# Two attention blocks: the product with V in two blocks, q/k parts straight from PSUM, and the row maximum ahead of the reciprocal

## The chip, the cores and the metric

The kernel runs on the 8 cores of one Trainium2 chip. Each core computes one of the 8 images, with no traffic between cores. The metric is the device time in microseconds of the slowest core. The engines of a core are named as in the profile: PE (TensorE matmuls) with PEld (its weight loads), DVE (VectorE), ACT (ScalarE), POOL (GpSimd), and SP (SyncE), which only issues copies here.

## The reference, cut to what matters

Two layers of the same kind follow each other; x is (8, 512, 32, 32), that is 512 channels by 1024 positions per image.

```python
xn = group_norm(x, 32 groups) * scale + bias
q, k, v = Wq @ xn + bq, Wk @ xn + bk, Wv @ xn + bv      # 8 heads of 64 channels
attn = softmax(q^T k / sqrt(64), axis=-1)               # 1024 x 1024 per head
out  = Wp @ concat_heads(attn @ v^T) + bp
x    = x + out
```

All in float32. The kernel reaches that precision by splitting operands: a *high* part in a format that PE multiplies at full rate (fp32r) and a *low* part, the rest. A product is then three matmuls (high x high, high x low, low x high).

## The kernel before, in words

**Tiling.** One layer (`n`) has three stages: group norm and the V projection (`project_parts`, `project_v`), the attention loop, and the output projection (`project_out`). The attention loop has 64 steps `g`, one for a block of 128 queries of one head (8 heads, 8 blocks each), and 3 further steps that drain it (`LAG = 3`). Four steps make a *period*: 512 queries, for which one product with V is done.

**One block's way.** `scores(g)` (L920) writes 128 x 1024 scores to half of `ps_s`, which holds two blocks. DVE's `row_max` (L719) takes the negated maximum; ACT's `exp` (L526) writes `probs` and the row sum; DVE's `row_inverse` (L725) inverts the sum; POOL's `normalise` (L375) multiplies. POOL's `split_pair` (L387, L390) makes the two half-precision parts of the first 256 columns, which SP transposes by a copy into `pair_t` (`flip_pair`, L305). The other 768 columns are transposed by PE three steps later (`transpose`, L937, two banks of `ps_t`); ACT's `probs_high` (L537) and DVE's `probs_low` (L731) write their parts, `probs_t` and `probs_t_low`. `probs_v(k)` (L956 to L971) is the product with V of period k, one accumulation in `ps_pv`: six matmuls of `probs_t`, two of `pair_t`, then the low parts in half-width matmuls. ACT's `copy_out` (L548), DVE's `out_sum` (L754), ACT's `out_high` (L557) and POOL's `split_out` (L415) bring the head's output into the form that the output projection reads.

**q and k of later heads** are projected inside the loop, three matmuls a step (`project_qk`, L857, a unit `i` is half a head's q and k). ACT's `qk_out` (L482) copies the unit with bias and scale to `qk_full`, `qk_high` (L493) rounds that to the high part, POOL's `qk_low` (L402) subtracts, and SP copies both parts to where `scores` reads them (`put_qk`, L270 and L274). Weights for later heads are loaded by SP and split by ACT (`weight_high`, L459) and DVE (`weight_low`, L743); the first unit of each layer by POOL (L359).

**What sets the order.** Nothing is scheduled automatically. Each engine runs its instructions in the order in which its block of code is written, and semaphores hold it until its inputs are there. The place of each piece in the loop stands in tables of step numbers: `COPY_AT`, `SUM_AT`, `SPLIT_OUT_AT`, `SPLIT_AT`, `OUT_PIECE_AT` and the function `qk_piece`. In the step of DVE the order is

```python
probs_low(g - LAG, 0); probs_low(g - LAG, 1)
if g in SUM_AT: out_sum(SUM_AT[g])
if 1 <= g <= G and not exp_early(g - 1): row_inverse(g - 1)
if g < G: row_max(g)
```

so `row_max(g)` stands behind `row_inverse(g - 1)`, except in the one step of a period for which `exp_early` holds. On PE, `probs_v(k)` stands at the end of step 4k+6, and `probs_high` of the next period's first block waits for it (`s_pv`), since there is one `probs_t`.

## Time and profile before

| | |
|---|---|
| device time, 3 runs | median 545.4 us (545.4 to 546.52) |
| the profiled execution | 544.47 us, span of its slowest core 542.5 us |
| busy, share of the span | PE 504.6 us (93%), PEld 374.7 (69%), POOL 407.8 (75%), DVE 382.7 (71%), ACT 382.5 (70%) |
| chain that ended last, by engine | PE 48%, POOL 23%, DVE 13%, ACT 7%, issue 5%, DMA 2% |
| granted TensorE clock, mean | 0.997 of full speed |

How to read it: the share of an engine is an average over all three stages; the loop of each layer takes some 217 of the 542.5 us. Matmuls are pipelined and their ends are modelled, so the duration of a PE row is no rate: the distance from one start to the next is. The chain of waits follows the last instruction back to what released it; that four engines share it says that the work hands over between them rather than that one of them runs alone.

### The profile page before, as it was taken

To read this page: it belongs to the slowest core of one execution; us is meant where nothing else is said; L and a number is where in the kernel's file an instruction comes from. 1 tells how busy PE (TensorE), PEld (TensorE's weight loads), DVE (VectorE), ACT (ScalarE), POOL (GpSimd) and SP (SyncE) were. 2 spreads that over 40 slices of the span, in tenths; PEclk is the share of its full clock that TensorE was granted. 3 is DMA by queue.
4 is the path that set the end of the run, shared out by engine and by line. 5 is a ranking of instruction groups with operands and counts; after the bars stand their busy time and mean duration, and the time that the engine had idled before them with its cause. 6 is when DMAs were issued, how large, how long until landed. Compare 5 with 4: busy or idle time off the path is not lost.

```text
span 542.5 us, 8506 instructions; the slowest of 8 cores (538.8 to 542.5 us)
## 1 busy us (share of the span) xinstructions
PE 504.6 (93%) x2656; PEld 374.7 (69%) x2656; DVE 382.7 (71%) x692; ACT 382.5 (70%) x721; POOL 407.8 (75%) x490
## 2 busy tenths in 40 slices
PE   1999899999999999999989989999999999999997
PEld 1777677767666767677668867776766666676675
DVE  3844777777777777886483377777777787778743
ACT  2366788788878888876224587888888878888730
POOL 1654978888888888888353377888888888888830
PEclk9999999999999999999989999999999999999999
DMA  7044747556565765631000747655575565455214
GB/s 235 28 84 131 128 100 123 108 122 126 123 121 114 126 122 119 121 60 39 11 0 14 201 87 118 103 121 100 119 133 103 112 106 100 97 98 97 48 29 148
DMA packets 91292, 55.26 MB, mean 102 GB/s; under 512 B 73072, under 2 KB 73200, under 8 KB 91248
## 3 DMA queue, kind: packets, MB, share of 16 engines
q1 hardware_dynamic: 90816, 54.29, 49.8%
q8 instruction: 22, 0.36, 0.3%
q10 hardware_dynamic: 432, 0.42, 0.3%
q14 instruction: 22, 0.18, 0.1%
HBM read 10.65 MB, written 2.10 MB: 23 GB/s over the span
## 4 chain that ended last, share of the span: by engine, by line
PE 48%; POOL 23%; DVE 13%; ACT 7%; issue 5%; DMA 2%; POOLq 0%; SPq 0%; ACTq 0%
POOL probs L375 8%; PE ps_s L920 8%; PE ps_t L937 8%; PE ps_qk L857 6%; PE ps_s L1010 5%; POOL pair L390 5%; PE ps_pv L956 5%; PE ps_s L868 4%; DVE probs_t_low L731 4%; PE ps_s L896 3%; POOL pair L387 3%; DVE neg_max L719 3%; PE ps_pv L967 3%; ACT probs L526 3%; POOL va L415 3%
## 5 line engine op out<-in xcount | busy, mean ns | idle before, releaser
L526 ACT ACTIVATE probs<-ps_s,neg_max 128x1024 f32<-128x1024 f32 x128 | 143.1, 1118 | 51.5 <-DVE neg_max L719 50.1
L375 POOL TENSOR_SCALAR probs<-probs,row_inv 128x1024 f32<-128x1024 f32 x128 | 144.3, 1127 | 34.6 <-DVE row_inv L725 25.8
L719 DVE TENSOR_REDUCE neg_max<-ps_s 128x1 f32<-128x1024 f32 x128 | 154.5, 1207 | 0.0
L920 PE MATMUL ps_s<-k_lh,q_parts 128*128 128x512 f32 x512 | 149.4, 413 | 4.5 <-issue 4.0
L731 DVE TENSOR_TENSOR probs_t_low<-ps_t,probs_t 128x384 f16<-128x384 f32 x256 | 130.2, 550 | 17.8 <-ACT probs_t L537 15.1
L537 ACT ACTIVATE probs_t<-ps_t 128x384 fp32r<-128x384 f32 x256 | 111.2, 488 | 26.4 <-PE ps_t L937 25.3
L937 PE MATMUL ps_t<-cst,probs 128*128 128x128 f32 x768 | 109.5, 278 | 11.9 <-DVE probs_t_low L731 10.9
L937 PEld LDWEIGHTS ps_t<-cst,probs 128*128 128x128 f32 x768 | 86.2, 140 | 48.1 <-issue 31.9
L920 PEld LDWEIGHTS ps_s<-k_lh,q_parts 128*128 128x128 f32 x512 | 86.9, 189 | 20.0 <-issue 7.1
L857 PE MATMUL ps_qk<-xn,wqk 128*128 128x512 f32 x336 | 95.0, 393 | 0.0
L390 POOL TENSOR_TENSOR pair<-probs,pair 128x256 f16<-128x256 f32 x128 | 86.5, 676 | 10.7
L725 DVE RECIPROCAL row_inv<-row_sum 128x1 f32<-128x1 f32 x128 | 20.9, 163 | 78.6 <-ACT probs L526 78.0
L857 PEld LDWEIGHTS ps_qk<-xn,wqk 128*128 128x128 f32 x336 | 62.9, 188 | 14.7 <-ACT qk_full L482 0.6
L387 POOL TENSOR_SCALAR pair<-probs 128x256 f16<-128x256 f32 x128 | 58.9, 460 | 11.2
L415 POOL TENSOR_TENSOR va<-head_out,va 64x512 fp32r<-64x512 f32 x32 | 40.7, 1273 | 17.5 <-ACT va L557 15.2
L956 PE MATMUL ps_pv<-probs_t,va 128*128 128x512 f32 x192 | 49.1, 391 | 0.0
L402 POOL TENSOR_TENSOR qk_part<-qk_full,qk_part 128x512 fp32r<-128x512 f32 x32 | 40.8, 1276 | 8.1 <-ACT qk_part L493 6.2
L956 PEld LDWEIGHTS ps_pv<-probs_t,va 128*128 128x128 f32 x192 | 35.9, 188 | 8.5 <-issue 0.6
L1010 PE MATMUL ps_s<-va,wvp 128*128 128x512 f32 x150 | 38.3, 401 | 1.3 <-POOL va L415 1.0
L451 ACT ACTIVATE xn<-xin,g_shift,g_scale 128x512 fp32r<-128x512 f32 x16 | 12.2, 807 | 30.6 <-DVE g_shift L648 30.6
L1010 PEld LDWEIGHTS ps_s<-va,wvp 128*128 128x128 f32 x150 | 27.0, 188 | 8.9 <-POOL va L415 1.8
L548 ACT ACTIVATE head_half<-ps_pv,par 64x512 f32<-64x512 f32 x32 | 22.0, 687 | 9.8 <-PE ps_pv L971 9.1
(72 smaller groups left out, 520.8 us busy)
## 6 DMA issues: line engine op xcount, KB each, us to landing
k_lh<-qk_part SPq DMA_DIRECT2D x64, 128.0 KB, 2.3
q_parts<-qk_part SPq DMA_DIRECT2D x32, 256.0 KB, 3.1
q_parts<-qk_part SPq DMA_DIRECT2D x64, 128.0 KB, 3.2
raw<-weights SPq DMA_DIRECT2D x31, 256.0 KB, 2.9
pair_t<-pair SPq DMA_TRANSPOSE x128, 2.5
out<-xin SPq DMA_DIRECT2D x8, 256.0 KB, 2.1
xin<-x SPq DMA_DIRECT2D x3, 512.0 KB, 9.8
xin<-x SPq DMA_DIRECT2D x2, 256.0 KB, 5.5
```

The lines of the kernel that those rows point to most:

```text
L375: nc.gpsimd.tensor_scalar(probs[:, s, :], probs[:, s, :], row_inv[:, g % 4:g % 4 + 1], PROB_SCALE, ALU.mult, ALU.mult).then_inc(s_norm, 1)
L387: nc.gpsimd.tensor_scalar(pair[:, s, 0, :], probs[:, s, 0:CD], 1.0, 1.0, ALU.mult, ALU.mult).then_inc(s_pone, 1)
L390: nc.gpsimd.tensor_tensor(pair[:, s, 1, :], probs[:, s, 0:CD], pair[:, s, 0, :], ALU.subtract).then_inc(s_ptwo, 1)
L526: nc.scalar.activation(probs[:, g % LAG, :].rearrange("p (b n) -> p b n", b=2), ps_s[:, b:b + 2, :], ACT.Exp, bias=neg_max[:, g % 4:g % 4 ...
L537: nc.scalar.activation(probs_t[:, KB * b:KB * b + KB, q:q + P], ps_t[:, b, 0:P * KB].rearrange("p (k q) -> p k q", k=KB), ACT.Copy).then_i ...
L719: nc.vector.reduce_max(neg_max[:, g % 4:g % 4 + 1], ps_s[:, b:b + 2, :], AX.XY, negate=True).then_inc(s_max, 1)
L731: nc.vector.tensor_tensor(probs_t_low[:, KB * b:KB * b + KB, q:q + P], ps_t[:, b, 0:P * KB].rearrange("p (k q) -> p k q", k=KB), probs_t[: ...
L857: last = nc.tensor.matmul(ps_qk[:, :], wqk[:, h % 2, w, P * (j % CT):P * (j % CT) + P], xn[:, v, j % CT, HALF * k:HALF * k + HALF], start= ...
L920: last = nc.tensor.matmul(ps_s[:, b + k, :], q_parts[:, w, s, P * qt:P * qt + P], k_lh[:, s, HALF * k:HALF * k + HALF], start=w == 0, stop ...
L937: last = nc.tensor.transpose(ps_t[:, b, P * k:P * k + P], probs[:, g % LAG, P * c:P * c + P], ident)
L956: nc.tensor.matmul(ps_pv[:, :], v_view[:, h, kt, :], probs_t[:, kt, :], start=kt == 0, stop=False)
L1010: mm = nc.tensor.matmul(bank, wvp[:, o, w, P * ct:P * ct + P], a_view[:, ct, v, HALF * k:HALF * k + HALF], start=i in firsts, stop=i in lasts)
```

## The change

The product with V is cut into two functions. `probs_v_low(k)` takes what needs the low parts and the transposed pair, and opens the accumulation; it stands at the end of step 4k+8. `probs_v_high(k)` takes the six wide matmuls, closes the accumulation and stands at the end of step 4k+10. `probs_t` and `probs_t_low` get two buffers, so `probs_high` waits for the product of two periods ago. `flip_pair` waits for the new semaphore `s_pvlow`.

The q/k matmuls come six at a time, in the steps 4m+3 and 4m+1 (`QK_PIECE`, `QK_FROM`). `qk_full` and `qk_out` go: ACT's `qk_high` reads the PSUM bank with the bias, and `qk_low` is now DVE's, from the same bank. The scale that `qk_out` applied moves into the q half of the weights, so `weight_high` and `weight_low` of a q/k unit are two instructions of half the size each. The first weight split of each layer goes from POOL to DVE. SP's `put_qk` moves from the second to the first step of a period, ahead of that step's `flip_pair`.

On DVE `row_max(g)` stands ahead of `row_inverse(g - 1)` in every step, and `exp_early` goes; `qk_low` and `out_sum` stand at the head of a step. On ACT `copy_out` stands at the head of a step and `out_high` at its end. Besides, `g_neg_scale` now shares the tile of `g_dev`, and the scratch for descriptors of POOL's queue is set to 1024.

On PE, from one product to the next in the middle of a layer, before: `ps_t` are the transposes, `ps_s` the scores, `ps_qk` the q/k matmuls, `ps_pv` the product with V.

```order
L937 MATMUL ps_t<-cst,probs 128x128 x6
L920 MATMUL ps_s<-k_lh,q_parts 128x512 x4
L857 MATMUL ps_qk<-xn,wqk 128x512 x3
L956 MATMUL ps_pv<-probs_t,va 128x512 x6
L961 MATMUL ps_pv<-pair_t,v_two 128x512 x2
L967 MATMUL ps_pv<-probs_t_low,v_short 64x512 x6
L969 MATMUL ps_pv<-pair_t,v_third 64x512
L971 MATMUL ps_pv<-pair_t,v_two 64x512
L969 MATMUL ps_pv<-pair_t,v_third 64x512
L971 MATMUL ps_pv<-pair_t,v_two 64x512
L937 MATMUL ps_t<-cst,probs 128x128 x6
```

All 18 matmuls of the product stand in one step, and each step has three q/k matmuls. The same place on PE now, from a low block to the wide one:

```order
L956 MATMUL ps_pv<-probs_t_low,v_short 64x512 x6
L962 MATMUL ps_pv<-pair_t,v_third 64x512
L964 MATMUL ps_pv<-pair_t,v_two 64x512
L962 MATMUL ps_pv<-pair_t,v_third 64x512
L964 MATMUL ps_pv<-pair_t,v_two 64x512
L967 MATMUL ps_pv<-pair_t,v_two 128x512 x2
L937 MATMUL ps_t<-cst,probs 128x128 x6
L920 MATMUL ps_s<-k_lh,q_parts 128x512 x4
L857 MATMUL ps_qk<-xn,wqk 128x512 x6
L937 MATMUL ps_t<-cst,probs 128x128 x6
L920 MATMUL ps_s<-k_lh,q_parts 128x512 x4
L977 MATMUL ps_pv<-probs_t,va 128x512 x6
```

The low block, the six q/k matmuls and the wide block now stand in three steps one after the other. On DVE in the loop before, over one period (`neg_max` is the row maximum, `row_inv` the reciprocal, `head_out` is `out_sum`, `wqk` a weight split):

```order
L731 TENSOR_TENSOR probs_t_low<-ps_t,probs_t 128x3x128 x2
L754 SCALAR_TENSOR_TENSOR head_out<-ps_pv,head_half 64x512
L725 RECIPROCAL row_inv<-row_sum 128x1
L719 TENSOR_REDUCE neg_max<-ps_s 128x1
L743 TENSOR_TENSOR wqk<-raw,wqk 128x512
L731 TENSOR_TENSOR probs_t_low<-ps_t,probs_t 128x3x128 x2
L725 RECIPROCAL row_inv<-row_sum 128x1
L719 TENSOR_REDUCE neg_max<-ps_s 128x1
L731 TENSOR_TENSOR probs_t_low<-ps_t,probs_t 128x3x128 x2
L725 RECIPROCAL row_inv<-row_sum 128x1
L719 TENSOR_REDUCE neg_max<-ps_s 128x1
```

And now, from the end of a step with a weight split on:

```order
L655 SCALAR_TENSOR_TENSOR wqk<-raw,wqk 128x4x64
L657 TENSOR_TENSOR wqk<-raw,wqk 128x4x64
L730 TENSOR_TENSOR probs_t_low<-ps_t,probs_t 128x3x128 x2
L718 TENSOR_REDUCE neg_max<-ps_s 128x1
L724 RECIPROCAL row_inv<-row_sum 128x1
L738 SCALAR_TENSOR_TENSOR qk_part<-ps_qk,qk_shift,qk_part 128x512
L730 TENSOR_TENSOR probs_t_low<-ps_t,probs_t 128x3x128 x2
L718 TENSOR_REDUCE neg_max<-ps_s 128x1
L724 RECIPROCAL row_inv<-row_sum 128x1
L749 SCALAR_TENSOR_TENSOR head_out<-ps_pv,head_half 64x512
L730 TENSOR_TENSOR probs_t_low<-ps_t,probs_t 128x3x128 x2
L718 TENSOR_REDUCE neg_max<-ps_s 128x1
```

The reciprocal follows the maximum, `qk_low` (L738) is new on DVE, and weight split, `qk_low` and `out_sum` stand in different steps, where two of them stood in one. The diff, cut to its core:

```diff
+QK_PIECE = 6
+QK_FROM = (-1, 1)
+QK_PUT = 0
...
-COPY_AT = {4 * k + 7: k for k in range(NG - 1)}
-SUM_AT = {4 * k + 8: k for k in range(NG - 1)}
-SPLIT_OUT_AT = {4 * k + (9 if k < NG - 2 else 8): k for k in range(NG - 1)}
+PV_LOW_AT = {4 * k + 8: k for k in range(NG - 1)}
+PV_HIGH_AT = {4 * k + 10: k for k in range(NG - 2)} | {G: NG - 2}
+COPY_AT = {g + 1: k for g, k in PV_HIGH_AT.items()}
+SPLIT_OUT_AT = {g + 1: k for g, k in COPY_AT.items()}
...
-OUT_PIECE_AT = {55: (0, 0), 56: (0, 1), 57: (0, 2), 59: (1, 0), 60: (1, 1), 61: (1, 2)}
-PARTIAL_AT = 58
+OUT_PIECE_AT = {55: (0, 0), 57: (0, 1), 58: (0, 2), 61: (1, 0), 62: (1, 1), 63: (1, 2)}
+PARTIAL_AT = 59
...
-        probs_t = sb("probs_t", [P, KP, HALF], F32R)
-        probs_t_low = sb("probs_t_low", [P, KP, HALF], F16)
+        probs_t = sb("probs_t", [P, 2, KP, HALF], F32R)
+        probs_t_low = sb("probs_t_low", [P, 2, KP, HALF], F16)
...
-            i, lo = 2 + (g + 2) // 4, PIECE * ((g + 2) % 4)
-            return (i, lo, lo + PIECE) if i < 2 * HEADS else None
-        def exp_early(g):
-            return 6 <= g < G and g % 4 == 2
+            for piece, since in enumerate(QK_FROM):
+                i = 2 + (g - since) // 4
+                if (g - since) % 4 == 0 and 2 <= i < 2 * HEADS:
+                    return i, QK_PIECE * piece, QK_PIECE * piece + QK_PIECE
...
-                    sp.wait_ge(s_pv, NG * n + k - 1)
+                    sp.wait_ge(s_pvlow, NG * n + k - 1)
...
-                    i = g // 4 + 2
-                    if g % 4 == 1 and i < 2 * HEADS:
+                    i = (g - QK_PUT) // 4 + 2
+                    if g % 4 == QK_PUT % 4 and 2 <= i < 2 * HEADS:
...
-                qk_low(0)
-                v_last(0)
-                v_last(1)
-                qk_low(1)
-                weight_low(n, 0)
+                for t in range(KD):
+                    v_last(t)
                 for g in range(G + LAG):
...
-                nc.scalar.activation(unit_parts(i)[:, 0, :], raw[:, s, :], ACT.Copy).then_inc(s_whigh, 1)
+                high = unit_parts(i)[:, 0, :]
+                if USES[i][0] == "qk":
+                    nc.scalar.activation(q_or_k(high, 0), q_or_k(raw[:, s, :], 0), ACT.Copy, scale=SCALE)
+                    nc.scalar.activation(q_or_k(high, 1), q_or_k(raw[:, s, :], 1), ACT.Copy).then_inc(s_whigh, 1)
+                else:
+                    nc.scalar.activation(high, raw[:, s, :], ACT.Copy).then_inc(s_whigh, 1)
...
-                def qk_out(i):
+                def qk_high(i):
                     act.wait_ge(s_qk, 16 * n + i + 1)
-                    if i:
-                        act.wait_ge(s_qklow, 16 * n + i)
-                    nc.scalar.activation(qk_full[:, :], qk_bank(i), ACT.Identity, bias=qk_shift[:, n, i // 2:i // 2 + 1],
-                                         scale=qk_scale[:, :]).then_inc(s_qkfull, 1)
-                def qk_high(i):
-                    act.wait_ge(s_qkfull, 16 * n + i + 1)
                     if i:
                         s, k, count = (i - 1) // 2 % 2, (i - 1) % 2, HEADS // 2 * n + (i - 1) // 4 + 1
                         act.wait_ge(s_kput[s][k], K_PUTS * count)
                         act.wait_ge(s_qput[s][k], Q_PUTS * count)
-                    nc.scalar.activation(qk_part[:, 0, :], qk_full[:, :], ACT.Copy).then_inc(s_qkhigh, 1)
+                    nc.scalar.activation(qk_part[:, 0, :], qk_bank(i), ACT.Identity,
+                                         bias=qk_shift[:, n, i // 2:i // 2 + 1]).then_inc(s_qkhigh, 1)
...
-                    if g % 4 == 0 and b == 0 and g:
-                        act.wait_ge(s_pv, NG * n + g // 4)
+                    if g % 4 == 0 and b == 0 and NG * n + g // 4 >= 2:
+                        act.wait_ge(s_pv, NG * n + g // 4 - 1)
...
+                    if g in COPY_AT:
+                        copy_out(COPY_AT[g])
                     if g >= LAG:
                         probs_high(g - LAG, 0)
                         probs_high(g - LAG, 1)
-                    if qk_piece(g - 1) and qk_piece(g - 1)[2] == 3 * CT:
-                        qk_high(qk_piece(g - 1)[0])
-                    if 1 <= g <= G and not exp_early(g - 1):
+                    if 1 <= g <= G:
                         exp(g - 1)
                     if qk_piece(g) and qk_piece(g)[2] == 3 * CT:
-                        qk_out(qk_piece(g)[0])
+                        qk_high(qk_piece(g)[0])
                     if g in COPY_AT:
-                        copy_out(COPY_AT[g])
-                    if exp_early(g):
-                        exp(g)
-                    if g in SUM_AT:
-                        out_high(SUM_AT[g])
+                        out_high(COPY_AT[g])
...
+            def weight_low(n, i):
+                dve.wait_ge(s_whigh, units_done(n, i))
+                if i == 0:
+                    dve.wait_ge(s_wlow, units_done(n - 1, UNITS - 1))
+                raw_i, high, low = raw[:, i % RAW, :], unit_parts(i)[:, 0, :].bitcast(F32), unit_parts(i)[:, 1, :]
+                if USES[i][0] == "qk":
+                    nc.vector.scalar_tensor_tensor(q_or_k(low, 0), q_or_k(raw_i, 0), SCALE, q_or_k(high, 0), ALU.mult,
+                                                   ALU.subtract)
+                    nc.vector.tensor_tensor(q_or_k(low, 1), q_or_k(raw_i, 1), q_or_k(high, 1), ALU.subtract).then_inc(s_wlow, 1)
+                else:
+                    nc.vector.tensor_tensor(low, raw_i, high, ALU.subtract).then_inc(s_wlow, 1)
...
+                def qk_low(i):
+                    dve.wait_ge(s_qkhigh, 16 * n + i + 1)
+                    nc.vector.scalar_tensor_tensor(qk_part[:, 1, :], qk_bank(i), qk_shift[:, n, i // 2:i // 2 + 1],
+                                                   qk_part[:, 0, :].bitcast(F32), ALU.add, ALU.subtract).then_inc(s_qklow, 1)
...
+                qk_low(0)
                 for t in range(KD):
                     v_minus_one(t)
-                for t in range(KD, QT):
+                for t in range(KD, 4):
                     v_low(t)
+                qk_low(1)
+                for t in range(max(4, KD), QT):
+                    v_low(t)
+                weight_low(n, 0)
                 for g in range(G + LAG):
+                    if qk_piece(g - 1) and qk_piece(g - 1)[2] == 3 * CT:
+                        qk_low(qk_piece(g - 1)[0])
+                    if g in COPY_AT:
+                        out_sum(COPY_AT[g])
                     if g >= LAG:
                         probs_low(g - LAG, 0)
                         probs_low(g - LAG, 1)
-                    if g in SUM_AT:
-                        out_sum(SUM_AT[g])
-                    if 1 <= g <= G and not exp_early(g - 1):
-                        row_inverse(g - 1)
                     if g < G:
                         row_max(g)
-                    if exp_early(g):
-                        row_inverse(g)
+                    if 1 <= g <= G:
+                        row_inverse(g - 1)
                     if g in SPLIT_AT and (n < N - 1 or SPLIT_AT[g] < FIRST_NEXT):
-                        weight_low(SPLIT_AT[g])
+                        weight_low(n, SPLIT_AT[g])
...
-                def probs_v(k):
+                def probs_v_low(k):
                     h = k // 2
                     if k == 0:
...
                     else:
                         pe.wait_ge(s_osum, NG * n + k)
-                    for b in range(2):
-                        pe.wait_ge(s_phigh, 2 * G * n + 8 * k + 7 + b)
-                        for kt in range(KB * b, KB * b + KB):
-                            nc.tensor.matmul(ps_pv[:, :], v_view[:, h, kt, :], probs_t[:, kt, :], start=kt == 0, stop=False)
-                    for j in range(4):
-                        pe.wait_ge(s_pair[j], 16 * (NG * n + k + 1))
-                    for kt in range(KD):
-                        nc.tensor.matmul(ps_pv[:, :], v_two[:, h, kt, :], pair_t[:, k % 2, kt, :], start=False, stop=False)
                     pe.wait_ge(s_plow, 2 * G * n + 8 * k + 8)
                     for kt in range(KP):
                         r = slice(CH * (kt % 2), CH * (kt % 2) + CH)
-                        nc.tensor.matmul(ps_pv[r, :], v_short[:, h, kt, :], probs_t_low[:, kt, :], start=False, stop=False)
+                        nc.tensor.matmul(ps_pv[r, :], v_short[:, h, kt, :], probs_t_low[:, k % 2, kt, :], start=kt < 2,
+                                         stop=False)
+                    for j in range(4):
+                        pe.wait_ge(s_pair[j], 16 * (NG * n + k + 1))
                     for kt in range(KD):
                         nc.tensor.matmul(ps_pv[0:CH, :], v_third[:, h, kt, :], pair_t[:, k % 2, kt, :], start=False,
-                                         stop=kt == KD - 1)
-                        last = nc.tensor.matmul(ps_pv[CH:P, :], v_two[:, h, kt, 0:CH], pair_t[:, k % 2, KD + kt, :],
-                                                start=False, stop=kt == KD - 1)
+                                         stop=False)
+                        nc.tensor.matmul(ps_pv[CH:P, :], v_two[:, h, kt, 0:CH], pair_t[:, k % 2, KD + kt, :], start=False,
+                                         stop=False)
+                    for kt in range(KD):
+                        last = nc.tensor.matmul(ps_pv[:, :], v_two[:, h, kt, :], pair_t[:, k % 2, kt, :], start=False,
+                                                stop=False)
+                    last.then_inc(s_pvlow, 1)
+                def probs_v_high(k):
+                    h = k // 2
+                    pe.wait_ge(s_phigh, 2 * G * n + 8 * k + 8)
+                    for kt in range(KP):
+                        last = nc.tensor.matmul(ps_pv[:, :], v_view[:, h, kt, :], probs_t[:, k % 2, kt, :], start=False,
+                                                stop=kt == KP - 1)
                     last.then_inc(s_pv, 1)
...
-                    if g >= 6 and g % 4 == 2:
-                        probs_v((g - 6) // 4)
+                    if g in PV_LOW_AT:
+                        probs_v_low(PV_LOW_AT[g])
+                    if g in PV_HIGH_AT:
+                        probs_v_high(PV_HIGH_AT[g])
+                probs_v_low(NG - 1)
+                probs_v_high(NG - 1)
```

## Rows read from the trace of the kernel before

**Rows 1.** Windows, layer 0, twelve periods; columns: us, busy time (instructions), granted clock, DMA.
```profile
67.12:224.36 157.24, 150.69 (x840) 110.72 (x838) 123.44 (x214) 128.99 (x250) 137.83 (x167) 1.00 0.61 118
```

**Rows 2.** Page part 5: busy, mean ns | idle before, releaser.
```profile
L526 ACT ACTIVATE probs<-ps_s,neg_max 128x1024 f32<-128x1024 f32 x128 | 143.1, 1118 | 51.5 <-DVE neg_max L719 50.1
...
L719 DVE TENSOR_REDUCE neg_max<-ps_s 128x1 f32<-128x1024 f32 x128 | 154.5, 1207 | 0.0
...
L731 DVE TENSOR_TENSOR probs_t_low<-ps_t,probs_t 128x384 f16<-128x384 f32 x256 | 130.2, 550 | 17.8 <-ACT probs_t L537 15.1
L537 ACT ACTIVATE probs_t<-ps_t 128x384 fp32r<-128x384 f32 x256 | 111.2, 488 | 26.4 <-PE ps_t L937 25.3
L937 PE MATMUL ps_t<-cst,probs 128*128 128x128 f32 x768 | 109.5, 278 | 11.9 <-DVE probs_t_low L731 10.9
...
L920 PEld LDWEIGHTS ps_s<-k_lh,q_parts 128*128 128x128 f32 x512 | 86.9, 189 | 20.0 <-issue 7.1
...
L725 DVE RECIPROCAL row_inv<-row_sum 128x1 f32<-128x1 f32 x128 | 20.9, 163 | 78.6 <-ACT probs L526 78.0
```

**Rows 3.** Timeline of PE, one period: start, duration, instruction.
```profile
67.12 0.87 PE L937 MATMUL ps_t<-cst,probs 128*128 128x128 f32 x6
...
72.19 0.82 PE L937 MATMUL ps_t<-cst,probs 128*128 128x128 f32 x6
72.76 1.17 PE L920 MATMUL ps_s<-k_lh,q_parts 128*128 128x512 f32 x4
73.76 0.85 PE L857 MATMUL ps_qk<-xn,wqk 128*128 128x512 f32 x3
74.45 0.82 PE L937 MATMUL ps_t<-cst,probs 128*128 128x128 f32 x6
...
76.73 1.52 PE L956 MATMUL ps_pv<-probs_t,va 128*128 128x512 f32 x6
78.09 0.60 PE L961 MATMUL ps_pv<-pair_t,v_two 128*128 128x512 f16 x2
...
79.83 0.87 PE L937 MATMUL ps_t<-cst,probs 128*128 128x128 f32 x6
```

**Rows 4.** Timeline of POOL, later period.
```profile
108.72 1.13 POOL L375 TENSOR_SCALAR probs<-probs,row_inv 128x1024 f32<-128x1024 f32 x1
109.94 0.41 POOL L387 TENSOR_SCALAR pair<-probs 128x256 f16<-128x256 f32 x1
...
111.20 1.13 POOL L375 TENSOR_SCALAR probs<-probs,row_inv 128x1024 f32<-128x1024 f32 x1
112.41 0.71 POOL L387 TENSOR_SCALAR pair<-probs 128x256 f16<-128x256 f32 x1
...
116.69 1.28 POOL L415 TENSOR_TENSOR va<-head_out,va 64x512 fp32r<-64x512 f32 x1
118.04 1.27 POOL L402 TENSOR_TENSOR qk_part<-qk_full,qk_part 128x512 fp32r<-128x512 f32 x1
```

**Rows 5.** Timeline of DVE, same period.
```profile
112.11 0.75 DVE L743 TENSOR_TENSOR wqk<-raw,wqk 128x512 fp32r<-128x512 f32 x1
```

**Rows 6.** Timeline of PE, marks of the two loops.
```profile
224.36 0.87 PE L937 MATMUL ps_t<-cst,probs 128*128 128x128 f32 x6
...
262.61 0.98 PE L1010 MATMUL ps_s<-va,wvp 128*128 128x512 f32 x3
...
330.23 0.87 PE L937 MATMUL ps_t<-cst,probs 128*128 128x128 f32 x6
...
486.93 0.87 PE L937 MATMUL ps_t<-cst,probs 128*128 128x128 f32 x6
...
526.04 0.98 PE L1010 MATMUL ps_s<-va,wvp 128*128 128x512 f32 x3
```

**Rows 7.** Groups by shape: busy, mean ns | idle before.
```profile
L482 ACT ACTIVATE qk_full<-ps_qk,qk_shift,qk_scale 128x512 f32<-128x512 f32 x30 | 23.3, 778 | 3.5 <-PE ps_qk L896 2.9 <-PE ps_qk L857 0.6
...
L761 DVE SCALAR_TENSOR_TENSOR xin<-ps_s,par,xin 128x512 f32<-128x512 f32 x14 | 10.2, 745 | 18.2 <-PE ps_s L1010 18.2
```

More of the change, by code:

```diff
@@ L242, in unit_parts, with q_or_k @@
             return wqk[:, at % 2] if kind == "qk" else wvp[:, at]
+        def q_or_k(unit, s):
+            return unit.rearrange("p (c s m) -> p c s m", s=2, c=CT)[:, :, s, :]
         def units_done(n, i):
@@ L430, in _ @@
                     if g in SPLIT_OUT_AT:
-                        split_out(SPLIT_OUT_AT[g], s_ptwo, G * n + g)
+                        split_out(SPLIT_OUT_AT[g], s_ptwo, G * n + min(g, G))
                 split_out(NG - 1, s_ptwo, G * n + G)
```

47 lines of the change are left out of this document (14 added, 33 removed).

## The prediction

> **What bounds the kernel now.** I read the page first, then PE's timeline of one period, then those of POOL and DVE beside it, then the marks that measure stretches. A step g is one block of 128 queries of one head; four steps are a period, and there are 16 periods in each of two layers.
>
> PE is busy for 150.69 of 157.24 us in twelve periods of layer 0, at a granted clock of 1.00 [rows 1]. Its real floor is read from starts, since the ends are modelled. When nothing is late, six transposes T take 0.57 us (72.19 to 72.76), four score matmuls S 1.00, three q/k matmuls Q 0.69, and the product with V 3.10 (76.73 to 79.83), of which the six wide matmuls come first with 1.36 and the rest takes 1.74 [rows 3]. A period is 4 x (0.57 + 1.00 + 0.69) + 3.10 = 12.14; with T at 0.63 after the product, 12.2. Measured from mark to mark, twelve periods last 157.24 us (67.12 to 224.36) and 156.70 us (330.23 to 486.93), so 13.10 and 13.06 each [rows 3, 6]. The room is 0.9 us a period.
>
> That room reads larger than the busy share would allow: 157.24 - 150.69 is only 6.55 us idle per layer, while twelve times 0.9 is 10.8. Six transposes count as 0.82 busy although the next work starts after 0.57 [rows 3]. The Trainium skill says the same of such tracks (Perfetto Trace Analysis, section Identifying the Most-Contended Engine): the matmul track is no measure of distance to the limit, weight-load time is a better one. By the busy share as it stands the loops could give back 13 us at most, by the starts 21; the trace bears out the page, and I go by the starts.
>
> What spends the room: PE's work is uneven. Three steps of a period hold 2.26 us and the fourth 5.4. In the three short ones the others cannot follow. POOL needs 2.48 a step (108.72 to 111.20), 1.35 for L415 and about 1.37 for qk_low (L402), 12.6 in all; it runs almost without a gap [rows 4]. DVE waits 78.0 us at 92 reciprocals for the exponential, with the next row maximum queued behind; ACT waits 50.1 us for row maxima; T waits 10.9 us for probs_low, and S 7.1 us in the weight-load track with no releaser shown, 14 times, the number of head changes, so I take it for the q/k copies [rows 2].
>
> **The change, part by part.**
>
> Product in two blocks. No matmul is added. The low block (1.74) goes to step 4m, the wide one (1.36) to 4m+2, six q/k matmuls (1.38) to 4m+1 and 4m+3. Steps become 3.31, 2.95, 2.93 and 2.95 us. The second buffer of probs_t lets ACT write the next period's probabilities while the product of the last is still due; without it this order would stall.
>
> q/k parts from PSUM. POOL loses L402 (1.27 per period): its need falls to 11.3. ACT loses one of two activations, the other reads PSUM at about 0.78 [rows 7]. DVE gains one scalar_tensor_tensor with one PSUM operand; nearest row L761, 0.745 [rows 7]. DVE's busy time goes from 123.44/12 = 10.3 [rows 1] to 11.0. One weight split ahead of each layer's loop also comes to DVE, and each q/k weight split is two instructions of half size on ACT and DVE. Not shown in the trace: between no extra and twice the 0.75 of L743 [rows 5]; I take 0.2 extra, as half the data goes through each.
>
> Port. POOL's first pair instruction took 0.71 instead of 0.41 while DVE ran L743 [rows 4, 5]. The Trainium skill has a rule for it (SBUF — State Buffer, section on the shared port pair): a DVE instruction with two SBUF inputs and a GpSimd instruction that reads SBUF exclude each other, the later one waits in full; the trace agrees, 0.3 us. The new qk_low reads PSUM and one SBUF tensor, like probs_low, beside which POOL keeps 0.41. The weight split still has two SBUF inputs and now starts after the reciprocal that releases POOL's normalisation (1.13), so DVE may be the one that waits, up to 1.1 us in three of four periods. That is the second rival's price below.
>
> Row maximum before the reciprocal. Today row_max(g) waits behind reciprocal(g-1), hence behind exp(g-1): a chain of 1.21 + 1.12 + 0.16 plus handoffs, 2.6 us per step, over the 2.26 of a short step. Afterwards row_max(g) waits for S(g) alone. The cost is that reciprocal(g-1), and POOL's normalisation behind it, start up to 1.2 us later.
>
> Does the rest fit into 12.14? By hand over a period, t = 0 at the start of step 4m+2, 0.1 us per handoff, pairs of probs_high 0.85 and probs_low 1.0, exp 1.2, row_max 1.2 [rows 2]. ACT qk_high to 0.85; DVE qk_low to 1.7, probs_low to 2.7, row_max(4m+2) to 3.9, reciprocal 4.05; ACT probs_high to 1.7, exp(4m+1) to 2.9; S(4m+3) wants it at 3.5. Step 4m+3 starts at 2.93: copy_out, which waits for the wide block, to 3.75; out_sum 4.7; probs_low 5.7; row_max 6.9; exp(4m+2) to 5.8, wanted at 6.45. Step 4m+4 at 5.88: its T needs the first half of probs_low at 5.2 and the second, for its second half, at 5.7 against 6.2. Normalisation of 4m+1 is done at 5.3 against 5.88. DVE: probs_low 8.0, row_max 9.2, weight split 10.2. Step 4m+5 at 9.19: probs_low 11.2, row_max 12.4; ACT is done with exp(4m+4) at 11.65. At 12.14 the pattern repeats with DVE at 0.4 and its next input, qk_low's, at 0.95. So nothing is late, but margins are 0.5 to 0.7 us at three places. Per period the bounds are 12.2 (PE floor) and 13.1 (as many waits as now); I take 12.35, near the floor since each release above comes before its need.
>
> SP. The q/k copies are issued before the transposed pair of step 4m instead of behind it. They wait for qk_low at 1.7, the pair of 4m is ready near 3.5, that of 4m-1 before 0; neither queues behind the other for long. K is then needed at 6.45; second issue at 2.4 and a copy of 2 to 4 us, so up to 0.3 us may stay of the present 0.5 per head.
>
> Ends. From the last mark to the first output matmul after the product: 38.25 and 39.11 us [rows 6]. PE's work there is 12 T, 9 S, 18 output matmuls in threes, three groups of nine at 0.23, three products: 6.8 + 9.0 + 4.1 + 6.2 + 9.3 = 35.5. Of 2.8 and 3.6 us of waits, the chain through the reciprocal makes a good part; I take half, 3.2 in all. The loop start I leave at 0, between 1 us lost per layer (qk_low and a weight split now stand on DVE before the first maximum) and 1 us won (the chain breaks there too). The normalisation, V projection and output stages keep their instructions.
>
> Sum: 157.24 + 156.70 - 24 x 12.35 = 17.5; ends 3.2; together 20.7. The profiled execution took 544.47 us, span 542.5; so 523.8. The median of the runs is 545.4, 0.9 above, giving 524.7; I say 524.
>
> **Rivals.**
>
> PE alone sets the pace: 12.2 a period and all waits of the ends gone, 313.94 - 292.8 + 6.4 = 27.5: 518. For it: the hand run shows no late release. Against: 0.5 us margins and several handoffs a step.
>
> DVE becomes the bound: need 11.0, plus the wait for the exclusive port (up to 1.1 in three of four periods) and for copy_out and qk_high, about 0.9: 12.75. Then 313.94 - 306 + 1.6 = 9.5: 536. Against: row_max no longer idles behind exp.
>
> Slower: normalisation comes too late. The ring T, S(g), row_max(g), reciprocal(g-1), normalisation, T(g-1) spans two steps: 0.57 + 1.00 + 1.2 + 0.16 + 1.13 plus five handoffs = 4.6, well under 6. If POOL is each time still in the pair split (1.3), 5.9; with split_out (1.35) too, 7.2. Two such halves are 13.1, and the port wait makes 13.4: 24 x 0.32 - 1.6 = 6 lost, 551. It decides once reciprocals find POOL busy in every step, that is if the reciprocal comes over 0.6 us later than in the hand run. Against: POOL's need fell to 11.3.
>
> The change without effect: POOL's relief is real and PE's order changes, so only an unseen wait of 0.7 us a period would do it.
>
> **Numbers.** Forecast (520 to 529) 0.50, PE alone (below 520) 0.22, DVE bound (529 to 541) 0.18, no effect 0.04, slower 0.06. Runs of this kernel tell a difference over 0.2% (1.1 us) from none. Faster 0.90, same 0.04, slower 0.06. The range 515 to 535 leaves out the far end of the first rival and the upper half of the second.
>
> **What would show it.** Right: DVE's wait for exp at the reciprocal falls from 78 to under 20 us; POOL's busy time falls by about 41 us; marks of T twelve periods apart at 146 to 150 us; waits of ACT at copy_out for the wide block without a wait of PE after them. Wrong: T waiting for POOL's normalisation or for probs_low in most periods, L-rows of weight splits over 1 us, or S waiting after each head change for longer than today. A mark distance over 153 us would make the forecast wrong.

## The result, and the profile after

The changed kernel takes 526.05 us (median of four runs, 525.55 to 526.36) against 545.4 (544.84 to 546.52): a ratio of 0.964 with a 95% interval of 0.9625 to 0.966, 19.35 us less. The forecast was 524. Its profiled execution took 525.55 us, with a span of 523.6. A few executions of the kernels below, in which the cores of one die had a lower granted clock and the time was 4 to 9% longer, are left out of all times.

The same stretch as in [rows 1], twelve periods of layer 0 from T of step 7 to T of step 55; columns as there (PE, PEld, DVE, ACT, POOL):

```profile
65.91:212.14 146.23, 146.23 (x840) 113.02 (x841) 128.76 (x233) 122.86 (x244) 123.73 (x156) 1.00 0.63 128
```

157.24 became 146.23 with the same 840 matmuls, and PE's busy time now fills it. DVE went from 123.44 to 128.76, POOL from 137.83 to 123.73. The granted clock is 1.00 as before, so none of this is clock. In the page's part 4 (the chain that ended last, by engine) PE's share rose from 48% to 70%:

```profile
PE 70%; POOL 14%; issue 7%; DVE 4%; ACT 3%; DMA 1%; POOLq 0%; SPq 0%; DVEq 0%; ACTq 0%
```

The groups that answer [rows 2] (busy, mean ns | idle time before, with its releaser), from the page and the views by line of ACT, DVE and PEld:

```profile
L518 ACT ACTIVATE probs<-ps_s,neg_max 128x1024 f32<-128x1024 f32 x128 | 143.5, 1121 | 6.4 <-DVE neg_max L718 5.2
...
L730 DVE TENSOR_TENSOR probs_t_low<-ps_t,probs_t 128x384 f16<-128x384 f32 x256 | 130.2, 549 | 26.4 <-ACT probs_t L529 25.1
L738 DVE SCALAR_TENSOR_TENSOR qk_part<-ps_qk,qk_shift,qk_part 128x512 fp32r<-128x512 f32 x30 | 22.5, 751 | 19.0 <-ACT qk_part L484 19.0
...
L724 DVE RECIPROCAL row_inv<-row_sum 128x1 f32<-128x1 f32 x128 | 19.4, 152 | 0.9 <-ACT probs L518 0.9
...
L937 PE MATMUL ps_t<-cst,probs 128*128 128x128 f32 x768 | 105.7, 273 | 4.2 <-POOL probs L380 2.7
L920 PEld LDWEIGHTS ps_s<-k_lh,q_parts 128*128 128x128 f32 x512 | 87.0, 189 | 12.3 <-issue 1.5
```

DVE's wait at the reciprocal fell from 78.0 to 0.9 us, ACT's wait for row maxima from 50.1 to 5.2, the unnamed wait of S from 7.1 to 1.5, and PE's own idle time ahead of T from 11.9 to 4.2. The first two are large numbers; the experiments show which of them were worth anything.

PE over the start of a steady period (start, duration, instruction, compare [rows 3]):

```profile
157.53 0.82 PE L937 MATMUL ps_t<-cst,probs 128*128 128x128 f32 x6
158.10 1.17 PE L920 MATMUL ps_s<-k_lh,q_parts 128*128 128x512 f32 x4
159.10 1.54 PE L857 MATMUL ps_qk<-xn,wqk 128*128 128x512 f32 x6
160.48 0.82 PE L937 MATMUL ps_t<-cst,probs 128*128 128x128 f32 x6
161.05 1.17 PE L920 MATMUL ps_s<-k_lh,q_parts 128*128 128x512 f32 x4
162.06 1.54 PE L977 MATMUL ps_pv<-probs_t,va 128*128 128x512 f32 x6
163.43 0.82 PE L937 MATMUL ps_t<-cst,probs 128*128 128x128 f32 x6
```

Starts follow each other by 0.57, 1.00 and 1.38, with no bracket of a wait behind a row: that is the floor that the prediction worked out from starts. From one low block to the next it is 12.17 to 12.19 us, period after period (155.88, 168.07, 180.24).

Stage by stage, between starts on PE's timeline, in us (the profiled executions; both ends of the change are 18.9 apart there):

| stretch | before | after | change |
|---|---|---|---|
| start to first S, layer 0 | 45.96 | 47.52 | +1.6 |
| first S to T of step 7, layers 0 and 1 | 21.16, 21.14 | 18.39, 18.40 | +0.3, +0.4 * |
| twelve periods | 157.24, 156.70 | 146.23, 146.82 | -11.0, -9.9 |
| T of step 55 to the first output matmul after the product | 38.25, 39.11 | 41.83, 41.81 | +0.5, -0.4 * |
| that matmul to layer 1's first S; to the end | 46.48, 16.51 | 46.37, 16.23 | -0.1, -0.3 |

\* One product (3.1 us of PE's work) left the first of these stretches and came to the last; it is taken out. The whole gain is in the periods. The 1.6 us ahead of the first S vary from core to core; as a mean over all cores the first S came 1.0 us later, and the first matmul, which waits for the input, 0.3.

A new wait stands at each loop's start. PE, layer 0, the bracket naming idle time and its releaser:

```profile
47.52 1.07 PE L920 MATMUL ps_s<-k_lh,q_parts 128*128 128x512 f32 x4
50.25 1.65 PE L857 MATMUL ps_qk<-xn,wqk 128*128 128x512 f32 x6 [1.66 <-DVE wqk L657]
```

DVE at the same place:

```profile
48.83 0.69 DVE L711 TENSOR_TENSOR va<-ps_s,va 128x512 fp32r<-128x512 f32 x1 [2.03 <-ACT va L504]
49.44 0.42 DVE L655 SCALAR_TENSOR_TENSOR wqk<-raw,wqk 128x256 fp32r<-128x256 f32 x1
49.77 0.42 DVE L657 TENSOR_TENSOR wqk<-raw,wqk 128x256 fp32r<-128x256 f32 x1
```

The first weight split, which came from POOL, stands behind the last V split in DVE's queue; DVE is idle 2.03 us ahead of that, and PE waits 1.66 us for the split, in each layer (the second stands at 303.07).

### The profile page after: what moved, and what is told of

Read it like the earlier page. It is cut to its first block, busy times and chain, and to the rows that moved or that the text cites. A ratio compares the mean times of both kernels' runs of the same rounds, so it can differ in the third digit from the quotient of the medians.

```text
span 523.6 us, 8474 instructions; the slowest of 8 cores (519.3 to 523.6 us)
## 1 busy us (share of the span) xinstructions
PE 494.4 (94%) x2656; PEld 379.1 (72%) x2656; DVE 396.3 (76%) x742; ACT 363.5 (69%) x705; POOL 365.5 (70%) x456
## 4 chain that ended last, share of the span: by engine, by line
PE 70%; POOL 14%; issue 7%; DVE 4%; ACT 3%; DMA 1%; POOLq 0%; SPq 0%; DVEq 0%; ACTq 0%
PE ps_s L920 17%; PE ps_qk L857 13%; PE ps_t L937 12%; PE ps_pv L977 7%; POOL probs L380 6%; PE ps_pv L956 4%; PE ps_s L1016 4%; PE ps_s L896 3%; POOL pair L395 3%; PE ps_pv L967 3%; PE ps_pv L962 2%; PE ps_s L868 2%; POOL pair L392 2%; POOL va L414 1%; DMA xin<-x 1%
## 5 line engine op out<-in xcount | busy, mean ns | idle before, releaser
L380 POOL TENSOR_SCALAR probs<-probs,row_inv 128x1024 f32<-128x1024 f32 x128 | 151.7, 1185 | 64.8 <-DVE row_inv L724 58.2
L730 DVE TENSOR_TENSOR probs_t_low<-ps_t,probs_t 128x384 f16<-128x384 f32 x256 | 130.2, 549 | 26.4 <-ACT probs_t L529 25.1
L937 PEld LDWEIGHTS ps_t<-cst,probs 128*128 128x128 f32 x768 | 90.3, 140 | 26.9 <-POOL probs L380 8.0
L937 PE MATMUL ps_t<-cst,probs 128*128 128x128 f32 x768 | 105.7, 273 | 4.2 <-POOL probs L380 2.7
L857 PE MATMUL ps_qk<-xn,wqk 128*128 128x512 f32 x336 | 86.3, 392 | 3.3 <-DVE wqk L657 3.3
L392 POOL TENSOR_SCALAR pair<-probs 128x256 f16<-128x256 f32 x128 | 51.7, 404 | 12.4 <-DMA pair_t<-pair 1.3
L414 POOL TENSOR_TENSOR va<-head_out,va 64x512 fp32r<-64x512 f32 x32 | 41.0, 1282 | 21.0 <-ACT va L549 18.8
L540 ACT ACTIVATE head_half<-ps_pv,par 64x512 f32<-64x512 f32 x32 | 21.9, 683 | 32.1 <-PE ps_pv L977 32.1
L484 ACT ACTIVATE qk_part<-ps_qk,qk_shift 128x512 fp32r<-128x512 f32 x30 | 20.6, 687 | 23.5 <-PE ps_qk L857 19.9
L738 DVE SCALAR_TENSOR_TENSOR qk_part<-ps_qk,qk_shift,qk_part 128x512 fp32r<-128x512 f32 x30 | 22.5, 751 | 19.0 <-ACT qk_part L484 19.0
L749 DVE SCALAR_TENSOR_TENSOR head_out<-ps_pv,head_half 64x512 f32<-64x512 f32 x32 | 21.9, 683 | 17.0 <-POOL va L414 9.1
L445 ACT ACTIVATE xn<-xin,g_shift,g_scale 128x512 fp32r<-128x512 f32 x16 | 12.2, 806 | 31.6 <-DVE g_shift L634 31.6
```

Source lines behind the costliest of these rows:

```text
L380: nc.gpsimd.tensor_scalar(probs[:, s, :], probs[:, s, :], row_inv[:, g % 4:g % 4 + 1], PROB_SCALE, ALU.mult, ALU.mult).then_inc(s_norm, 1)
L392: nc.gpsimd.tensor_scalar(pair[:, s, 0, :], probs[:, s, 0:CD], 1.0, 1.0, ALU.mult, ALU.mult).then_inc(s_pone, 1)
L730: nc.vector.tensor_tensor(probs_t_low[:, g // 4 % 2, KB * b:KB * b + KB, q:q + P], ps_t[:, b, 0:P * KB].rearrange("p (k q) -> p k q", k=KB ...
L857: last = nc.tensor.matmul(ps_qk[:, :], wqk[:, h % 2, w, P * (j % CT):P * (j % CT) + P], xn[:, v, j % CT, HALF * k:HALF * k + HALF], start= ...
L937: last = nc.tensor.transpose(ps_t[:, b, P * k:P * k + P], probs[:, g % LAG, P * c:P * c + P], ident)
```

## The experiments

All are compared with the kernel before in the same sessions (medians 545.3 to 546.2). The period is a twelfth of the distance between the same two T marks in layer 0.

| kernel | us | ratio to before, interval | period |
|---|---|---|---|
| before | 545.4 | 1 | 13.10 |
| after | 526.05 | 0.964 (0.9625 to 0.966) | 12.19 |
| undo_order | 525.7 | 0.9645 (0.963 to 0.966) | 12.18 |
| max_first_only | 560.0 | 1.029 (1.026 to 1.033) | 13.61 |
| pool_plus | 555.5 | 1.019 (1.0165 to 1.021) | 13.04 |
| parts_only | 570.1 | 1.045 (1.0405 to 1.049) | 13.98 |
| one_place | 559.3 | 1.027 (1.025 to 1.028) | 13.57 |
| together_copy_later | 565.9 | 1.038 (1.036 to 1.039) | 13.86 |
| together_recip_first | 567.1 | 1.039 (1.036 to 1.0415) | 13.87 |
| threes | 540.6 | 0.991 (0.989 to 0.9925) | 12.78 |
| dve_plus | 535.5 | 0.9805 (0.979 to 0.982) | 12.42 |
| weight_early | 520.8 | 0.955 (0.953 to 0.958) | 12.19 |
| sum_late | 521.7 | 0.955 (0.9535 to 0.9565) | 12.30 |

**Row maximum ahead of the reciprocal.** Taken out of the changed kernel (undo_order, whose lines these are), and done alone to the old one (max_first_only, the opposite move):

```diff
-                    if g < G:
-                        row_max(g)
                     if 1 <= g <= G:
                         row_inverse(g - 1)
+                    if g < G:
+                        row_max(g)
```

> The changed kernel with the reciprocal ahead of the row maximum again on DVE, in every step; all else as changed. Theory A (even steps on PE and the relief of POOL give the time): a step now has 2.95 us of PE work, and the chain maximum, exponential, reciprocal takes 2.6, so it still fits: a period of 12.2 to 12.5 instead of 12.17, 526 to 533 us. Theory B (the chain through the reciprocal was what cost the time): the wait of DVE at the reciprocal comes back with some 70 us, the period goes to 12.8 or more, 540 us or above.

The time did not change. DVE's wait for the exponential came back as 39.2 us and cost nothing in the periods (12.18 us): with PE's steps at 2.93 us or more the prediction's chain of 2.6 us fits anyhow. At the ends two effects cancel: without the new order the stretch from the first S to T of step 7 is 0.9 us longer in each layer (19.28 us), and the one behind T of step 55 is 0.5 and 0.8 shorter (41.35 and 40.97).

> The kernel before with one edit: row maximum ahead of the reciprocal on DVE. Theory A: POOL (12.63 a period) and the long PE step stay, so at best 12.75 a period instead of 13.08: 537 to 545 us. Theory B: most of the gain, under 533 us. The rival of the prediction (normalisation comes too late): over 547 us.

15 us slower, beyond what theory A foresaw; the rival's number held. From POOL's timeline of this kernel:

```profile
153.81 0.41 POOL L387 TENSOR_SCALAR pair<-probs 128x256 f16<-128x256 f32 x1
154.30 0.68 POOL L390 TENSOR_TENSOR pair<-probs,pair 128x256 f16<-128x256 f32 x1
155.76 1.61 POOL L375 TENSOR_SCALAR probs<-probs,row_inv 128x1024 f32<-128x1024 f32 x1 [0.79 <-DVE row_inv L725]
```

And from DVE's, beside it:

```profile
154.37 1.23 DVE L719 TENSOR_REDUCE neg_max<-ps_s 128x1 f32<-128x1024 f32 x1
155.51 0.15 DVE L725 RECIPROCAL row_inv<-row_sum 128x1 f32<-128x1 f32 x1
155.69 0.69 DVE L743 TENSOR_TENSOR wvp<-raw,wvp 128x512 fp32r<-128x512 f32 x1
```

The reciprocal comes after the maximum, and POOL, which the old kernel keeps nearly full, stands 0.79 us for it and then 0.5 more beside DVE's split; PE later waits 16.5 us for normalisations (22 times), and S waits 10.1 us with no releaser named (4.0 in the kernel before). So the order alone is a loss, and in the changed kernel it is neither gain nor loss.

**POOL's relief.** Taken back by making the subtraction of `split_out` twice (pool_plus), and given alone to the old schedule (parts_only).

```diff
+                    nc.gpsimd.tensor_tensor(a_view[r, h // 2, 1, cols], head_out[r, :], ..., ALU.subtract).then_inc(s_twice, 1)
+                    pool.wait_ge(s_twice, NG * n + k + 1)
```

> The changed kernel with POOL's subtraction in split_out made twice, 1.35 us more of POOL per period, as much as the q/k subtraction that the change took from it. POOL's need is then 12.6 us a period, over PE's 12.17. Theory A: the relief of POOL was needed, period 12.6 to 12.75: 24 x 0.43 to 0.58 = 10 to 14 us more, 536 to 540 us. Theory B (POOL only follows the others): 526 to 529 us.

Worse than either said: the period is back at 13.0. POOL around the doubled subtraction:

```profile
162.36 1.58 POOL L381 TENSOR_SCALAR probs<-probs,row_inv 128x1024 f32<-128x1024 f32 x1 [0.29 <-DVE row_inv L728]
...
165.26 1.28 POOL L415 TENSOR_TENSOR va<-head_out,va 64x512 fp32r<-64x512 f32 x1
166.62 1.29 POOL L418 TENSOR_TENSOR va<-head_out,va 64x512 fp32r<-64x512 f32 x1
168.01 1.12 POOL L381 TENSOR_SCALAR probs<-probs,row_inv 128x1024 f32<-128x1024 f32 x1
```

L418 is the added one. From 156.5 to 169.7, over a whole period, 0.29 us is the only wait of POOL that its timeline shows; another 0.46 it loses when the normalisation runs beside DVE's split. POOL leads the chain with 63%, and T waits 19.8 us for normalisations. In the periods even steps on PE are worth nothing while POOL needs 13 us. What makes this kernel 10 us slower than the one before lies behind the periods: with the one product taken out, the stretches behind T of step 55 are 3.9 and 3.0 us longer than there and the output stages 1.2 and 2.6, where the added subtraction stands ahead of the output projection (PE waits 6.6 us for L418).

```diff
-QK_PIECE = 6
+QK_PIECE = 3
...
-PV_LOW_AT = {4 * k + 8: k for k in range(NG - 1)}
-PV_HIGH_AT = {4 * k + 10: k for k in range(NG - 2)} | {G: NG - 2}
+PV_HIGH_AT = {4 * k + 6: k for k in range(NG - 1)}
...
+                    if 1 <= g <= G and not exp_early(g - 1):
+                        row_inverse(g - 1)
```

> The kernel before with the q/k parts straight from PSUM alone (and two buffers of the probabilities): the product in one step and wide block first, the q/k matmuls in threes, the early exponential and the reciprocal ahead of the row maximum all as before. POOL needs 11.3 us a period instead of 12.6, DVE 11.0 instead of 10.3; PE's steps are 2.26, 2.26, 2.26 and 5.4. Theory A (POOL was the bound of the old period and its relief is most of the gain): period 12.2 to 12.6, 524 to 534. Theory B (relief and even steps are needed together; pool_plus has shown that the even steps without relief give nothing): period 12.8 or more, 540 to 550.

24 us slower than before, so theory A falls, and B's number was far too low. In this schedule relieving POOL alone harms. A new wait, for `qk_part`, shows in PE's timeline, and between two of its rows one of T:

```profile
150.50 0.93 PE L864 MATMUL ps_qk<-xn,wqk 128*128 128x512 f32 x3 [0.50 <-DVE qk_part L743]
...
162.16 0.92 PE L944 MATMUL ps_t<-cst,probs 128*128 128x128 f32 x6 [0.74 <-DVE probs_t_low L735]
...
164.70 0.50 PE L864 MATMUL ps_qk<-xn,wqk 128*128 128x512 f32 x1 [0.69 <-DVE qk_part L743]
```

In threes the next unit's matmuls follow in the very next step, and the bank `ps_qk` is now free only when DVE has read it too, where before one copy by ACT freed it (15.9 us of waits on PE, 26 times; T's wait for `probs_low` went from 10.9 to 17.4). In sixes a step without q/k matmuls lies between. The run changes several things together, so it prices the whole schedule, not this wait alone, and it is no clean test of the relief. Counted from start to start, 8.6 of the 10.5 us that layer 0's twelve periods lost stand between S and the q/k matmuls; without them the period would be some 13.3 us, an estimate, and still no gain.

**Even steps.** The product in one step (one_place), the same with the copy of the head's output a step later (together_copy_later) and with the old DVE order (together_recip_first); and the product in two blocks but q/k in threes (threes).

```diff
-PV_HIGH_AT = {4 * k + 10: k for k in range(NG - 2)} | {G: NG - 2}
+PV_HIGH_AT = {4 * k + 8: k for k in range(NG - 1)}
...
-COPY_AT = {g + 1: k for g, k in PV_HIGH_AT.items()}
+COPY_AT = {min(g + 2, G + 1): k for g, k in PV_HIGH_AT.items()}
```

The first pair of lines is one_place; together_copy_later has both.

> The changed kernel with both blocks of the product with V in the same step 4k+8, as one piece of 3.1 us; two buffers, order on DVE and everything else as changed. Theory A (even steps matter): steps of 4.7, 2.95, 1.57 and 2.95 us of PE work; the step of 1.57 can't be followed by POOL (2.48) and the ring of maximum and exponential, so 0.4 to 0.9 us a period come back: 536 to 547 us. Theory B (the order on DVE gave it): no loss, within 2 us of 526. A middle result would mean that engines catch up in the long step, as two score blocks are buffered.

> The changed kernel with both product blocks at the end of step 4k+8, as in one_place, but the copy of the head's output (and the sum and the split behind it) another step later, so that ACT and DVE no longer stand at the head of a step waiting for the product. PE's steps are then 4.67, 2.95, 1.57 and 2.95 us long, with the same sum. Theory A (uneven PE steps cost by themselves, since the short ones are too short for the others): 540 to 556, periods of 12.8 or more. Theory B (one_place lost by the engines standing at the product): within 4 us of the changed kernel, 522 to 530, period under 12.35.

> together_copy_later with the reciprocal ahead of the row maximum as before. Theory A (with uneven steps POOL's normalisation is the late one, so an earlier reciprocal helps; max_first_only lost 15 us by the same mechanism): at least 5 us faster than together_copy_later. Theory B (the old chain exp, reciprocal, maximum costs in short steps, as the prediction had it): slower than together_copy_later by 5 or more. Neither: within 3 us.

All three are slower than the kernel before, one_place by more than expected. DVE's order made no difference here either. The step without q/k matmuls is now 1.57 us. In one_place ACT and DVE stand at the product (ACT 1.89 us idle at `copy_out`, DVE 1.72 at `out_sum`), and in layer 0's twelve periods T waits 11.0 us for `probs_low` (12 times) and T's weight loads 16.7 for normalisations (13 times). Moving the copy later was to take that stop away, and the time got worse; but in together_copy_later DVE's timeline has `qk_low` and `out_sum` in one step, ahead of `probs_low`:

```profile
161.06 0.75 DVE L738 SCALAR_TENSOR_TENSOR qk_part<-ps_qk,qk_shift,qk_part 128x512 fp32r<-128x512 f32 x1 [0.62 <-ACT qk_part L484]
161.84 0.69 DVE L749 SCALAR_TENSOR_TENSOR head_out<-ps_pv,head_half 64x512 f32<-64x512 f32 x1
162.56 1.02 DVE L730 TENSOR_TENSOR probs_t_low<-ps_t,probs_t 128x384 f16<-128x384 f32 x2
```

The next T, due at 161.7, starts at 163.26 ([1.38 <-DVE probs_t_low L730]). So a later copy is no clean undoing: it moves `out_sum` into the step of `qk_low`. That unequal steps cost is shown for this order of ACT and DVE; whether the short step costs by itself, or because `copy_out` and `out_sum` at the head of a step wait for the whole product, stays open.

> The changed kernel with the q/k matmuls in threes in every step, as before, product still in two blocks. PE's steps are 4.0, 2.26, 3.62 and 2.26 us. Theory A (even steps are what counts): 529 to 540. Theory B (with the product split and POOL relieved there is slack enough): within 2 us of the changed kernel, 524 to 528.

540.6, just past the edge of what theory A gave: q/k in sixes in place of threes is worth 0.6 us a period, most of the gain. Not all of that is evenness. Counted from start to start, of the 7.1 us that layer 0's twelve periods lost 3.1 stand between T and S, and 2.5 between S and the q/k matmuls, where the bank of parts_only is waited for (1.6 us with DVE's `qk_low` named on PE, in the whole run). ACT's timeline:

```profile
157.80 0.69 ACT L540 ACTIVATE head_half<-ps_pv,par 64x512 f32<-64x512 f32 x1 [1.36 <-PE ps_pv L977]
```

POOL's, a few microseconds on:

```profile
161.56 1.12 POOL L380 TENSOR_SCALAR probs<-probs,row_inv 128x1024 f32<-128x1024 f32 x1 [1.44 <-DVE row_inv L724]
```

`copy_out` stands at the head of ACT's step and waits 1.36 us for the wide block (0.41 in the changed kernel); the exponential, the reciprocal and the normalisation behind it come late, and POOL idles 1.44 us. How that reaches PE in the gaps of 0.1 to 0.25 us of the next step is argued, not shown.

**How near DVE is.** `qk_low` made twice (dve_plus), 0.75 us a period:

```diff
+                    nc.vector.scalar_tensor_tensor(qk_part[:, 1, :], qk_bank(i), ..., ALU.add, ALU.subtract).then_inc(s_twice, 1)
+                    dve.wait_ge(s_twice, 16 * n + i + 1)
```

> The changed kernel with qk_low done twice on DVE, 0.75 us more per period for DVE alone (about 11.5 of 12.17 busy). Theory A (the second rival of the prediction, DVE close to being the bound: waits for the port, copy_out and qk_high eat its slack): 534 to 545, the period grows by 0.4 or more. Theory B (DVE has slack left as the trace reads): within 3 us of the changed kernel, period under 12.3.

Between the two: the periods of the two layers grew by 0.23 and 0.20 in place of 0.75, so some 0.5 us of slack took the rest. Both loops together are 5.2 us longer in the periods and 3.1 at their starts, where `qk_low` stands ahead of the first maximum.

**The wait at the loop's start.**

```diff
-                for t in range(max(4, KD), QT):
+                for t in range(max(4, KD), QT - 1):
                     v_low(t)
                 weight_low(n, 0)
+                v_low(QT - 1)
```

> The changed kernel with the first q/k weight split of a layer put on DVE ahead of the last V split instead of behind it. Theory A (the first q/k matmuls of the loop wait 1.66 us per layer for this split alone): the wait at 50.25 and 303.07 goes, 522 to 524.3. Theory B (the last V split or the first maximum then holds PE instead): within 1 us of the changed kernel.

520.8, 5 us faster than the changed kernel. In the profiled execution the waits of 1.66 are gone, and first S to T of step 7 takes 16.52 and 16.47 us in place of 18.39 and 18.40: 3.8 us. The rest is not explained by the edit: as means over the cores the spans differ by 5.0 us, of which 3.8 are these two stretches and 1.2 lie ahead of the two layers' first S, a time that differs by more from core to core.

> weight_early, and besides out_sum behind probs_low in the steps after 54, so that the transposes of the tail no longer wait behind it. Theory A (the waits of 0.47 and 0.30 us per layer before T in the tail were DVE's alone): 1.0 to 1.6 us faster than weight_early, about 519.5, and both waits gone. Theory B (the tail then waits for the head's output instead, in out_high and split_out): within 0.5 us of weight_early.

```diff
+                    late = g > 54
-                    if g in COPY_AT:
+                    if g in COPY_AT and not late:
                         out_sum(COPY_AT[g])
                     if g >= LAG:
                         probs_low(g - LAG, 0)
                         probs_low(g - LAG, 1)
+                    if g in COPY_AT and late:
+                        out_sum(COPY_AT[g])
```

These lines come on top of weight_early's.

Theory B: no gain. The second wait (0.30) went, the first only fell from 0.47 to 0.40, and an output matmul now waits for POOL's `va`, 0.68 us in layer 0 and 0.79 in layer 1 (0.42 in weight_early, in layer 1 alone). Two waits of PE in layer 0's periods (0.56 with no releaser named, at a head change, and 0.44 for a normalisation) make up most of what 12.30 is above 12.19. The two kernels are not told apart by their intervals.

## Why the prediction was right, and where it was not

*PE's floor from starts.* It held: 12.14 to 12.2 forecast, 12.17 to 12.19 measured, where the busy share would have allowed only 13 us in all and 20.9 came. The weight-load time, which the prediction calls the better measure, would not have given the floor here: PEld was busy for 113.02 of the 146.23 us in which PE had no time left.

*The period.* The term was mis-sized: 12.35 was chosen, for margins of 0.5 to 0.7 that might not hold; 12.19 and 12.23 were measured, so the loops gave 20.9 and not 17.5. The margins did hold: dve_plus shows half a microsecond of slack. On this term the rival in which PE alone sets the pace was right.

*The ends.* Missed: 3.2 us forecast, none measured. The step that fails is "the chain through the reciprocal makes a good part". In the kernel before, the waits that PE's timeline brackets in this stretch are of another kind: 0.6 ahead of S at the head change in each layer, and one for a transposed pair in layer 1. What else makes up the 2.8 and 3.6 us is spread over smaller gaps with no releaser shown.

```profile
228.28 1.15 PE L920 MATMUL ps_s<-k_lh,q_parts 128*128 128x512 f32 x4 [0.62 <-issue]
...
511.10 0.59 PE L961 MATMUL ps_pv<-pair_t,v_two 128*128 128x512 f16 x2 [1.24 <-DMA pair_t<-pair]
```

And undo_order, which has that chain again, is shorter here, not longer. In the changed kernel the tail stops at DVE. PE's timeline, layer 0:

```profile
226.87 0.92 PE L937 MATMUL ps_t<-cst,probs 128*128 128x128 f32 x6 [0.47 <-DVE probs_t_low L730]
...
248.02 0.92 PE L937 MATMUL ps_t<-cst,probs 128*128 128x128 f32 x6 [0.29 <-DVE probs_t_low L730]
```

ACT's and DVE's ahead of the first of these:

```profile
224.86 0.68 ACT L540 ACTIVATE head_half<-ps_pv,par 64x512 f32<-64x512 f32 x1 [1.71 <-PE ps_pv L977]
```

```profile
225.58 0.68 DVE L749 SCALAR_TENSOR_TENSOR head_out<-ps_pv,head_half 64x512 f32<-64x512 f32 x1 [1.64 <-ACT head_half L540]
226.19 1.00 DVE L730 TENSOR_TENSOR probs_t_low<-ps_t,probs_t 128x384 f16<-128x384 f32 x2
```

`copy_out` waits for the wide block, `out_sum` for `copy_out`, and `probs_low`, for which T waits, stands behind `out_sum`. At the second wait `out_sum` stands too, there for POOL's `split_out`.

*The loop start.* Taken as 0, between 1 lost and 1 won per layer. The net was 0.3 and 0.4 lost. The 1 us won was about right, since undo_order takes 0.9 more, but the wait on the other side, 1.66 us on PE, was not seen: the prediction weighed the split as load ahead of the first maximum, not as something that PE's first q/k matmuls need. With 1.6 more ahead of layer 0's first S, these misses ate the 3.4 us that the periods gave beyond the forecast, and 1.8 more. The total is close (525.55 against 523.8 for the profiled execution) because the errors cancel.

*Row maximum ahead of the reciprocal.* The sign of the profile came as forecast (78 to 0.9), its credit did not: undo_order has 39.2 us of that wait and takes the same time. A wait of DVE off the path was taken for a cost. In even steps the order won at the loop starts what it lost in the tails, and alone it costs 15 us.

*The slower rival.* Normalisation too late was no risk here since POOL had been relieved, as the prediction said; max_first_only and pool_plus show the mechanism where POOL is full, with periods of 13.6 and 13.0; T waits 16.5 and 19.8 us for normalisations there, and 2.7 in the changed kernel.

*POOL and ACT.* POOL's busy time fell by 42.3 us (forecast 41). The q/k copies: up to 0.3 us a head was thought to stay of S's wait, 1.5 us in all stayed of 7.1. `copy_out` waits for the wide block, 32.1 us in all, in the periods with no wait of PE behind it, as the prediction asked; in the tail T waits behind it, as shown above. `qk_low` took 0.751 (0.745 forecast), `qk_high` 0.687 (0.78), a weight split 0.42 twice (0.95 for both).

*The port.* The step had the wrong engine waiting. POOL's timeline of the changed kernel:

```profile
157.80 1.57 POOL L380 TENSOR_SCALAR probs<-probs,row_inv 128x1024 f32<-128x1024 f32 x1 [0.22 <-DVE row_inv L724]
```

DVE's, beside it:

```profile
157.69 0.42 DVE L655 SCALAR_TENSOR_TENSOR wqk<-raw,wqk 128x256 fp32r<-128x256 f32 x1
158.04 0.42 DVE L657 TENSOR_TENSOR wqk<-raw,wqk 128x256 fp32r<-128x256 f32 x1
```

The reciprocal releases both; DVE's split starts 0.11 us earlier and runs at its own speed, and the normalisation takes 1.57 instead of 1.12. DVE, with less slack, was spared. The Trainium skill (SBUF — State Buffer, section SBUF: two separate sides) has the later one blocked in full; the trace agrees in kind, with 0.45 us lost where by the rows 0.66 of the split was left.

## What to carry to other kernels

Read an engine's floor from starts in stretches where nothing waits, and test whether a large wait of another engine is on the path before it is credited: here 39 us of such a wait, put back, cost nothing. In a loop that hands over between four engines, steps of even length on the bound engine and relief of the second fullest gave the gain only together; of the parts that were tried alone or taken out, only the order of the maximum made no difference. Two limits stay: relief alone was tried only together with a new wait for the q/k bank, and no run has the changed kernel without its second buffers of `probs_t` and `probs_t_low`. When work moves from one queue to another, ask what stands ahead of it there and who waits for its result first: that one line was worth 5 us.
